# Three gaussians and five products a layer, centring copies on VectorE, a spread that alternates over array places, and silu operands of two layers loaded turned

**Profiler page.** How to read it: one execution, slowest core, us unless ns; L and a number is a source line. 1 busy time by engine, 2 the same in 40 slices (tenths; PEclk the granted TensorE clock), 3 DMA queues, 4 the chain that set the end, 5 groups by cost and what they waited for, 6 DMA issues and landing times.

```text
span 14293.7 us, 492192 instructions
## 1 busy us (share of the span) xinstructions
PE 11794.8 (83%) x213450; PEld 4832.0 (34%) x213450; DVE 11090.8 (78%) x8285; ACT 9764.3 (68%) x6405; POOL 702.6 (5%) x1160
## 2 busy tenths in 40 slices
PE   6666658888888888888888888888888888888887
PEld 2333323333333333333333333333333333333333
DVE  3444448888888888888888888888888888888887
ACT  4555537777767777777777777767767777776776
POOL 3333300000000000000000000000000000000000
PEclk8888869999999999999999999999999999999999
DMA  6555535554454545455545454555455445454554
GB/s 161 158 161 166 159 76 109 113 119 109 107 114 113 109 107 120 111 110 109 120 111 111 108 120 109 107 114 113 108 108 115 109 106 119 111 112 106 115 112 93
DMA packets 796555, 1663.28 MB, mean 116 GB/s; under 512 B 178225, under 2 KB 178578, under 8 KB 745458
## 3 DMA queue, kind: packets, MB, share of 16 engines
q1 hardware_dynamic: 737394, 1499.36, 47.4%
q0 software_dynamic: 57344, 134.33, 2.6%
HBM read 961.66 MB, written 671.10 MB: 114 GB/s over the span
## 4 chain that ended last, share of the span: by engine, by line
PE 59%; DVE 15%; issue 6%; ACT 4%; DMA 2%; SPq 1%; DVEq 0%; ACTq 0%
PE acc L1169 26%; PE acc L1250 12%; PE ln L1205 7%; DVE prod L1081 7%; PE ln L1169 5%; PE ln L1194 4%; PE ln L1209 4%; DVE uz L1040 2%; DVE z L1008 2%; DVE ua L1040 2%; PE acc L1260 2%; DMA gs<-gtab 2%; ACT sq L836 2%; DVE ya L1013 1%; ACT sq L839 1%
## 5 line engine op out<-in xcount | busy, mean ns | idle before, releaser
L1081 DVE SCALAR_TENSOR_TENSOR prod<-ratio,prod 128x2048 f32<-128x2048 f32 x2048 | 4676.4, 2283 | 131.4 <-PE acc L1169 7.6
L1081 DVE SCALAR_TENSOR_TENSOR prod<-ratio,anchor 128x2048 f32<-128x2048 f32 x1024 | 2339.1, 2284 | 99.1 <-PE acc L1169 69.9
L1169 PE MATMUL acc<-prod,cst 32*32 32x512 f32 x49152 | 2068.5, 604 | 214.1 <-DVE prod L1081 208.7
L819 ACT ACTIVATE anchor<-anchor 128x2048 f32<-128x2048 f32 x1024 | 1943.5, 1898 | 4.1
L814 ACT ACTIVATE anchor<-ua,shift 128x2048 f32<-128x2048 f32 x256 | 511.0, 1996 | 1322.4 <-DVE ua L1040 1322.4
L428 PE MATMUL pc<-X,gband 32*32 32x512 f32 x24320 | 1144.1, 686 | 290.8 <-DVE Y L353 209.1
L1194 PE MATMUL ln<-sq,s 128*32 128x256 f32 (+1 forms) x9216 | 749.8, 439 | 628.7 <-ACT sq L839 396.0
L1169 PEld LDWEIGHTS acc<-prod,cst 32*32 32x32 f32 x49152 | 851.3, 104 | 996.7 <-issue 794.5
L1205 PE MATMUL ln<-rstdp,spread_w 32*32 32x512 f32 x4096 | 1155.4, 600 | 2.7 <-ACT rstdp L849 1.6
L353 DVE SCALAR_TENSOR_TENSOR Y<-smap,nrm,pc 128x512 f32<-128x512 f32 (+1 forms) x768 | 529.1, 741 | 789.0 <-PE pc L428 789.0
L1169 PE MATMUL acc<-prod,wa 32*32 32x512 f32 x24576 | 1042.6, 627 | 51.0 <-DVE prod L1081 50.2
(11 more groups left out here) (175 smaller groups left out, 18260.9 us busy)
## 6 DMA issues: line engine op xcount, KB each, us to landing
xt<-y SPq DMA_DIRECT2D x512, 256.0 KB, 4.2
ysc<-y SPq DMA_DIRECT2D x1024, 128.0 KB, 2.9
yd<-ysc SPq DMA_DIRECT2D x256, 512.0 KB, 4.2
ya<-ysc SPq DMA_DIRECT2D x512, 256.0 KB, 4.6
asc<-ya SPq DMA_DIRECT2D x512, 256.0 KB, 4.6
dsc<-yd SPq DMA_DIRECT2D x256, 512.0 KB, 3.7
yd<-dsc SPq DMA_DIRECT2D x1024, 128.0 KB, 4.4
z<-asc SPq DMA_DIRECT2D x1024, 128.0 KB, 7.4
```

The costliest lines, as they stand in the source:

```text
L819: A(anchor[i][:, :], anchor[i][:, :], ACT.Exp, scale=-1.0).then_inc(anchor_ready, 1)
L1081: STT(out=prod[slot][:, :], in0=ratio[name][:, :], scalar=RATIO_MAX, in1=src[:, :], op0=ALU.min, op1=ALU.mult).then_inc(prod_ready, 1)
L1169: ins = MM(dst[32 * j:32 * j + 32, q, :], weights[32 * q:32 * q + 32, :], src[32 * q:32 * q + 32, 512 * j:512 * j + 512], start=start, sto ...
```

**Old kernel.**

| what | value |
|---|---|
| time, median of 3 | 14348.55 us (14331.51 to 14349.67) |
| the profiled execution | 14295.39 us, span 14293.7 us |
| busy in the span | TensorE 83%, VectorE 78%, ScalarE 68% |
| first part, 0 to 2150 us | TensorE 1371.87 us, VectorE 883.86, ScalarE 1093.50 |
| second part, 2150 to 14293 us | TensorE 10422.90 us, VectorE 10206.98, ScalarE 8670.75 |
| layer products on VectorE | 3072, mean 2.28 us |
| granted TensorE clock over the span | 0.931 |

**Computes.**

```python
def _fastkan(x, ln_g, ln_b, ws, wb, bb):
    ln = _layernorm(x, ln_g, ln_b)
    basis = jnp.exp(-((ln[..., None] - GRID) / DENOM) ** 2)   # GRID: 8 points from -2 to 2, DENOM 4/7
    flat = basis.reshape(*basis.shape[:-2], -1)
    return flat @ ws.T + jax.nn.silu(x) @ wb.T + bb
...
y = _layernorm(wins, pn_g, pn_b)                               # over the 32 channels: "p" in the kernel
a = _fastkan(y in one order of window rows, 16 values each, k1)
d = _fastkan(y in the other order, 16 values each, k2)
e = _fastkan(y.reshape(b, WS * WS, C), k3)                     # 32 channels each
z = a + d + e
z = _fastkan(z.reshape(b, WS * WS, C), k4)
out = z + wins
```

**Change tried.** The eight gaussians of a layer are three anchors and five products; they were two and six. The copies of the centred values into `u` are made on VectorE; ScalarE made them. The spread of the first norm goes over the four row groups in its inner loop. The silu operands of a and e are loaded from DRAM in another order of rows, and their silu runs in place; their silu terms are then 16 products of 32x32 weights in place of four of 128x128. The stages are put in another order on all engines, and the loop runs from -1 in place of -2, since the first norm of a tile is begun one period later.

```diff
-ANCHORS = (0, 4)
-PRODUCTS = (1, 2, 3, 5, 6, 7)
+ANCHORS = (0, 3, 6)
+PRODUCTS = (1, 2, 4, 5, 7)
-FACTORS = ((1, 6.0), (2, 10.0), (3, 12.0), (5, -2.0), (6, -6.0), (7, -12.0))
+FACTORS = ((1, 6.0), (2, 10.0), (5, -2.0), (7, -6.0))
...
# spread_out, the first norm
             for a in range(4):
                 g = 32 * a
                 if name == "p":
-                    for b in range(4):
-                        ins = MM(ln[g:g + 32, b, :], spread_w[g:g + 32, 32 * b:32 * b + 32], rstd[name][g:g + 32, :], start=True, stop=True,
+                    for q in range(4):
+                        g = 32 * q
+                        ins = MM(ln[g:g + 32, a, :], spread_w[g:g + 32, 32 * a:32 * a + 32], rstd[name][g:g + 32, :], start=True, stop=True,
                                  skip_group_check=True)
...
         def base(name, t):
             gate(s_ready[name], t + 1)
+            if name in "ae":
+                return tiles(acc, WEIGHTS[name][:, 256:288], sil[name], start=False, stop=False)
             for j in range(4):
                 ins = MM(acc[:, j, :], square_w[name][:, :], sil[name][:, 512 * j:512 * j + 512], start=False, stop=False,
                          skip_group_check=True)
...
# sync engine
+        def load_sa(t):
+            gate(y_stored, 128 * (t + 1))
+            gate(based["a"], t)
+            for g in range(4):
+                sp.dma_start(sil["a"][32 * g:32 * g + 32, :].rearrange("p (a w) -> p a w", a=4),
+                             dram(ysc, g * W, [[ROW, 32], [4 * W, 4], [1, W]])).then_inc(sa_loaded, 16)
+
+        def load_se(t):
+            gate(y_stored, 128 * (t + 1))
+            gate(based["e"], t)
+            load_pixels(sil["e"], ysc, se_loaded)
...
         def silus(t):
             if live(t):
-                act.wait_ge(ya_loaded, 64 * (t + 1))
-                silu("a", ya, t)
-                act.wait_ge(y_ready, t + 1)
-                silu("e", y, t)
+                act.wait_ge(sa_loaded, 64 * (t + 1))
+                silu("a", sil["a"], t)
+                act.wait_ge(se_loaded, 128 * (t + 1))
+                silu("e", sil["e"], t)
...
# ScalarE's order: the moves are gone, a third square and exponential of each layer are added
             if live(t - 1):
                 square("a", t - 1, 0)
                 ratios("a", t - 1)
                 power("a", t - 1, 0)
                 square("a", t - 1, 1)
-                move("e", t - 1)
                 power("a", t - 1, 1)
                 root("d", t - 1)
+                square("a", t - 1, 2)
+                power("a", t - 1, 2)
             silus(t - 1)
...
# VectorE's order after the change
+            apply("a", t - 1)
+            product("e", t - 2, 2), product("e", t - 2, 3)
+            apply("p", t)
+            product("e", t - 2, 4), product("a", t - 1, 0)
+            evacuate_z(t - 2)
+            product("a", t - 1, 1)
+            move("z", t - 2)
+            product("a", t - 1, 2)
+            apply("d", t - 1)
+            product("a", t - 1, 3)
+            move("e", t - 1)
+            product("a", t - 1, 4)
+            evacuate_y(t), evacuate_a(t - 1)
+            product("d", t - 1, 0), product("d", t - 1, 1)
+            apply("z", t - 2)
+            product("d", t - 1, 2)
+            normalise_x(t + 1)
+            product("d", t - 1, 3), product("d", t - 1, 4)
+            apply("e", t - 1)
+            transpose_yd(t)
+            product("z", t - 2, 0)
+            transpose_out(t - 1)
+            product("z", t - 2, 1), product("z", t - 2, 2), product("z", t - 2, 3)
+            move("a", t)
+            residual_weights(t - 2)
+            product("z", t - 2, 4), product("e", t - 1, 0)
+            move("d", t)
+            evacuate_out(t - 2)
+            product("e", t - 1, 1)
```

More of the change, by code:

```diff
@@ L518, in phase2 @@
     bias_w = sb("bias_w", P)
-    square_w = {n: sb("square_w" + n, P) for n in LAYERS}
+    square_w = {n: sb("square_w" + n, P) for n in "dz"}
     c32, c16, c32g = sb("c32", 32), sb("c16", 32), sb("c32g", 32)
@@ L564, in phase2 @@
     yd_ready = sem("yd_ready")
+    sa_loaded = sem("sa_loaded")
+    se_loaded = sem("se_loaded")
     s_ready = each("s_ready", "adez")
@@ L610, in periods @@
     def periods(eng, body):
-        first, last = 4, NT - 2
-        for t in range(-2, first):
+        first, last = 4, NT - 1
+        for t in range(-1, first):
             body(t, False)
@@ L708, in store_y @@
             gate(yd0_loaded, 32 * t)
+            gate(sa_loaded, 64 * t)
+            gate(se_loaded, 128 * t)
             gate(ya_loaded, 64 * t)
@@ L777, in body @@
         def body(t, fresh):
+            if live(t - 2):
+                load_fo(t - 2)
+            if live(t + 1):
+                load_x(t + 1)
+            if live(t):
+                store_y(t)
             if live(t - 1):
@@ L780, in body @@
             if live(t):
+                load_yd0(t)
+            if live(t - 1):
+                load_ad_a(t - 1)
+            if live(t):
                 load_ya(t)
-            if live(t - 2):
-                load_fo(t - 2)
             if live(t - 1):
@@ L786, in body @@
                 load_ad_d(t - 1)
-                load_ad_a(t - 1)
+            if live(t):
+                load_sa(t)
+                load_se(t)
             if live(t - 2):
                 store_result(t - 2)
[L790 to L794, removed]
         periods(sp, body)
@@ L843, in move, with evacuate_y, evacuate_a @@
             A(u[name][:, :], flat(), ACT.Copy).then_inc(moved[name], 1)
+        def evacuate_y(t):
+            act.wait_ge(y_summed, t + 1)
+            if not known(t) or t >= 1:
+                act.wait_ge(centred["e"], t)
+                act.wait_ge(y_stored, 128 * t)
+            A(y[:, :], flat(), ACT.Identity, bias=part("bp")).then_inc(y_ready, 1)
+        def evacuate_a(t):
+            act.wait_ge(basis_used, used("a", t))
+            A(ao[:, :], acc[:, :, :].rearrange("p a w -> p (a w)"), ACT.Identity, bias=part("ca")).then_inc(ao_ready, 1)
         def root(name, t):
@@ L871, in body @@
                 before[0] = ("p", t)
+            if live(t):
+                root("p", t)
+            if live(t - 2):
+                square("e", t - 2, 0)
+                ratios("e", t - 2)
+                power("e", t - 2, 0)
+                square("e", t - 2, 1)
             if live(t - 1):
                 deviation("a", t - 1)
+            if live(t - 2):
+                power("e", t - 2, 1)
+                square("e", t - 2, 2)
+            if live(t - 1):
                 root("a", t - 1)
-            if live(t - 2):
-                square("e", t - 2, 1)
-            if live(t - 1):
                 deviation("d", t - 1)
             if live(t - 2):
-                power("e", t - 2, 1)
+                power("e", t - 2, 2)
             if live(t - 1):
@@ L885, in body @@
                 square("a", t - 1, 1)
-                move("e", t - 1)
                 power("a", t - 1, 1)
                 root("d", t - 1)
+                square("a", t - 1, 2)
+                power("a", t - 1, 2)
             silus(t - 1)
+            if live(t - 2):
+                deviation("z", t - 2)
             if live(t - 1):
@@ L894, in body @@
             if live(t - 2):
-                move("z", t - 2)
-                deviation("z", t - 2)
+                root("z", t - 2)
             if live(t - 1):
                 square("d", t - 1, 1)
-            if live(t - 2):
-                root("z", t - 2)
-            if live(t - 1):
                 power("d", t - 1, 1)
                 deviation("e", t - 1)
+                square("d", t - 1, 2)
                 root("e", t - 1)
+                power("d", t - 1, 2)
             if live(t - 2):
@@ L912, in body @@
                 deviation("p", t + 1)
[L913 to L923, removed]
+            if live(t - 2):
+                square("z", t - 2, 2)
+                power("z", t - 2, 2)
         act.wait_ge(w_ready, 1)
@@ L947, in setup @@
             step(nc.vector.memset(s16[:, :], 0.0))
-            for n in LAYERS:
+            for n in "dz":
                 step(nc.vector.memset(square_w[n][:, :], 0.0))
@@ L1047, in evacuate_y @@
                 dve.wait_ge(y_stored, 128 * t)
-                dve.wait_ge(s_ready["e"], t)
             TS(y[:, :], flat(), part("bp"), None, ALU.add).then_inc(y_ready, 1)
@@ L1079, in product @@
                 dve.wait_ge(prod_ready, NP * n + p)
-            wait(dve, basis_used, NB * n + PRODUCTS[p - 3] + 1 if p >= 3 else NB * (n - 1) + PRODUCTS[p + NP - 3] + 1)
+            wait(dve, basis_used, NB * n + PRODUCTS[p - 3] + 1 if p >= 3 else NB * (n - 1) + PRODUCTS[range(p, NP, 3)[-1]] + 1)
             STT(out=prod[slot][:, :], in0=ratio[name][:, :], scalar=RATIO_MAX, in1=src[:, :], op0=ALU.min,
@@ L1084, in body @@
         def body(t, fresh):
-            if live(t - 2):
-                product("e", t - 2, 2)
             if live(t - 1):
@@ L1089, in body @@
```

(84 more changed lines are left out.)

**Estimate beforehand.** VectorE was to bound the kernel, ScalarE close behind, at 86.5 us a period. 128 periods make 11070, plus 2150 for the first part and 30 for ramps: 13,250 us, 8 in 10 between 12,900 and 13,650.

**Effect.** The edit saved 7.7% of the run time.

The kernel after the change takes 13,240.91 us (median of 4, 13,206.16 to 13,248.92), beside 14,343.54 us for the kernel before, run on the same chips. The ratio is 0.9228, with a 95% interval of 0.921 to 0.9245: 7.7% faster, 1,103 us.

A forecast was written before the change was run, and what follows sets the result against it.

The forecast's parts named there:

- The time: Whole kernel: 128 periods of 86.5 us make 11070, with 2150 for the first part and 30 for ramps 13,250 us.
- the shorter spread: VectorE's largest wait, for the spread of the first norm, was to come back: 6.1 us a period.
- the other 8: VectorE's remaining waits: later places of the output evacuation and of the applies were to give back some of 8 us.
- The work that goes away and comes: Busy time per tile after the change: TensorE some 70 us, VectorE 80.7, ScalarE 76.3.
- the copy out of PSUM: VectorE takes four copies a tile, each costing what the y evacuation does, 2.34 us, together 9.4.
- its waits: ScalarE, running in order, keeps waits for variances; at 10 us of those it needs 86 us a period.
- The larger miss: Spread of the first norm on TensorE: about 6.2 us a tile removed, from 7.3 for 16 products to 1.15.
- The silu terms of a and e: On TensorE, two terms fall from 3.63 to 1.15 us each, removing 5.0 us a tile.
- The limit moves to VectorE: The fullest engine sets the period: the limit goes from TensorE to VectorE at 80.7 us, ScalarE close behind at 76.3.
- The rival that did not come: ScalarE stalls 20 us for silu loads or products on single-buffer anchors: period 96.3, 14,500 us; chance of slower 0.05.
- the DMA share: Two extra loads of 1 MB a tile raise it from 0.50 to about 0.65, still off the chain.

**Why the prediction was right.**

**The main cause.** The kernel is faster because TensorE's longest stages on the chain were shortened (the spread of the first norm and the silu terms of a and e), and because the one stage of VectorE that waits for a load, the first scaling of the next tile's input, stands late enough to let that through. In the kernel after the change, with the serial spread put back alone it took 13,983 us (766 us lost), with the wide silu terms of a and e alone 13,708 us (491 lost), with both 14,479 us, slower than before (14,319). The other way round, the kernel before gained 513 us from the shortened stages alone, 156 us from the later scaling alone, and 964 us from both, 295 more than their sum, out of 1,103 for the whole change. The other parts (three anchors for two, the copies on VectorE, the turned loads, the rest of the order) bring the last 138 us or so together and were not tested one by one.

**What the other parts hide.** They put the first spread close behind the loop's turn, which comes every four periods, and there TensorE idles about 5 us. Against the kernel before with the shortened stages and the later scaling alone, whose periods are all near 88.8 us, they bring 2.9 us in three periods out of four (86.2 in place of 89.1) and lose 5.3 us in the fourth (93.4 in place of 88.1). So most of their gain is spent at that place. It is also where the 160 us go when the shortened stages are taken back: the fourth period is then 107.9 us, the others 95.6. No run moved the spread away from the turn.

**The time: right, in part by luck.** It was put at 13,250 us, with 86.5 us a period; measured were 13,241 and, counted in the same way, 86.6. The sum was VectorE's work of 80.7 us and 5.8 us of waits. Before the change VectorE idled 14.5 us a period; 6.1 were to come back from the shorter spread and some of the other 8 from later places. No row fixed how much of these would stay, and nothing in the sum knew of the loop's turn. The work was 1.3 us too large and the waits 0.8 us too small (6.6 us measured), which nearly cancel.

**The work that goes away and comes: right, with two sizes off.** VectorE was put at 80.7 us a period and measured 79.4; the copy out of PSUM was put at 2.34 us and took 2.28. ScalarE was put at 76.3 and measured 76.1, and its waits at 10 us where it idled 9.9 (860 - 760.5 in ten periods), 7.0 of it for variances as was said. TensorE was put at some 70 us and measured 73.2. The larger miss is the spread: 6.2 us were to go, since 16 products over different places take 1.15 us. These 16 go over only four places, four on each, and take 2.9 us of the chain; the stage fell from 8.5 to 4.1 us of busy time. The silu terms of a and e were to give 5.0 us; their busy time fell from 7.4 to 3.8 us, by 3.6. These two, 4.4 and 3.6, make up the whole step from 81.2 to 73.2. By the Trainium skill, "TensorEngine Tiling (Array Packing)", section Overview, the array works in 32x32 mode as 16 independent tiles, with up to 16 times the speed as the theoretical maximum. The traces go that way and stay well under the ceiling: the whole stage takes 8.6 us on one place at a time, 3.4 on four and 1.07 on sixteen, a factor of 8.

**The limit moves to VectorE: this step failed.** VectorE is the fullest engine after (79.4 of 86.0 us), but 55% of the chain is TensorE's and 11% VectorE's, and 6.4 us more of busy time in one TensorE stage (the serial spread put back) made the period 6.0 us longer (766 us / 128). Here the engines hand one PSUM tile back and forth, and the chain through all of them sets the period. The largest busy time is a floor, and 7 us under the period here. By the Trainium skill, "TensorEngine Tiling (Array Packing)", section Performance Considerations, the copy out of PSUM may become the bottleneck after TensorE is made faster by tiling. This trace does not show that: the evacuation of y has 2% of the chain and the largest of the copies, that into `uz`, 2%.

**What the forecast never named.** The wait for the next input's load (11.7 us in ten periods of the kernel before) is part of those other 8 us, of which the forecast named only the output evacuation and the applies. It is small only while TensorE is slow: in the kernel before with the shortened stages, moving that one stage to its later place brought 451 us (from 13,807 to 13,366 us, each against the kernel before on its own chip). In the finished kernel, putting it right behind the evacuation of y, one product earlier than it ever stood, cost 861 us (14,083 us), and VectorE idled 5.1 us a period for the load. The change had moved the stage behind three products, an evacuation and an apply: its start is 13.5 us behind that of the evacuation of y, where 4.6 us of work lay between. The forecast took the waits to shrink, and the stage's place is a large part of what made that true.

**The rival that did not come.** ScalarE was to stall for the silu operands' trip through DRAM. It waited 2.5 us in ten periods for them and 6.0 us for the last products on its anchors, far from the 20 us a period of that rival; the DMA share rose from 0.50 to 0.65, as put.

**What to carry to other kernels.**

Where engines pass a single buffer round, read a stage's worth from the chain of waits and not from which engine is fullest: shorten the stages that stand whole on the chain, on whatever engine. Then look again at every stage that waits for a load asked for inside the same period. A wait of 1 us in front of it can hold back several hundred microseconds of a relief elsewhere; put it as many stages behind its request as the load takes. Gains of reliefs and of order do not add: test them together and apart, in both kernels. And look at single periods beside the mean of ten: a cost that comes once in a written-out loop is hidden in the mean.

**What the runs showed of the hardware.**

Two things had not been expected. First, the granted clock of TensorE was mostly lower where TensorE waited more between its stages. In windows of about ten periods it was 0.96 in the kernel before, 0.90 with its stages shortened alone, 0.93 with the scaling moved as well, 0.93 in the kernel after, 0.88 with that stage put right behind the evacuation of y, and 0.86 in the slowest kernel (the copies on ScalarE). TensorE's busy share does not settle it: with the serial spread put back in the kernel after it was busy 86% and had 0.92, where the kernel before had 0.96 at the same share.

The clearest case is the serial spread behind the loop's turn. TensorE idled 2.9 and 2.0 us, and over the 24 us from the end of the first idle stretch the granted clock was 0.56, close to the lower of its two levels (1.2 of 2.4 GHz). One instruction of the stage took 1.06 us where it takes 0.59 at the full clock. The stage was busy 17.3 us in place of 8.8. So an idle stretch here was followed by a stage that took twice as long. What made TensorE idle at the turn the profile does not name. With the scaling put right behind the evacuation of y, the wide silu term d or z, 3.63 us at full clock, took up to 5.33 us in the chain:

```profile
8377.41 5.33 PE acc L1290 x8
```

An estimate from the windows: TensorE's busy time a period is 731.77 / 860 x 86.6 = 73.7 us after, and 730.93 / 900 x 93.2 = 75.7 us with the stage there (93.2 is (14,083 - 2,150) / 128). These 2.0 us a period, 256 us, and the 653 us of waiting for the load are together 909 us, beside the 861 us that this place cost; they overlap in part. The same sum for the shortened stages alone against those with the later scaling gives 1.8 us a period of the 3.4 that lie between them. That the clock is the cause of these shares was read from the traces and not tested by itself.

Second, 16 small products over four places on the diagonal of the array took 3.4 us in the chain for the whole stage, more than a quarter of the 8.6 us that they take one after another on one place at a time (2.15 us). In that form the four write the same PSUM bank on different partitions. Whether that, the issue of the instructions or something else is the reason stays open; no run changed it.
